# Two bias additions moved from GpSimd to Vector, two score maxima ahead of the roots, the pixel gather ahead of the moments

**Trace summary.** How to read it: one execution, slowest core, us unless ns; L and a number is a source line. 1 busy time by engine, 2 the same in 40 slices (tenths; PEclk the granted TensorE clock), 3 DMA queues, 4 the chain that set the end, 5 groups by cost and what they waited for, 6 DMA issues and landing times. The chain is left out here.

```text
span 3764.6 us, 82608 instructions
## 1 busy us (share of the span) xinstructions
PE 3078.7 (82%) x17928; PEld 1695.3 (45%) x17928; DVE 3086.6 (82%) x11127; ACT 2897.8 (77%) x7558; POOL 2553.2 (68%) x3993
## 2 busy tenths in 40 slices
PE   5888888888888888888888888888888888888755
PEld 2444444444444444444444444444444444444432
DVE  6888889888887988888888888988888898888731
ACT  0544888878887887878878787888888788788877
POOL 2555777777777777767766776776777777777753
PEclk9999999999999999999999999999999999999855
DMA  2111111111111111111111111111111111111000
GB/s 82 45 45 39 49 54 59 55 58 50 54 58 49 62 51 54 58 49 55 59 49 55 58 54 50 59 60 54 55 58 54 50 59 55 56 51 54 23 29 33
DMA packets 64737, 197.81 MB, mean 53 GB/s; under 512 B 11391, under 2 KB 14632, under 8 KB 64168
## 3 DMA queue, kind: packets, MB, share of 16 engines
q1 hardware_dynamic: 53928, 172.76, 14.2%
q0 software_dynamic: 10240, 18.89, 2.0%
HBM read 134.60 MB, written 57.02 MB: 51 GB/s over the span
## 5 line engine op out<-in xcount | busy, mean ns | idle before, releaser
L422 PE MATMUL banks<-wcT,xc 128*128 128x512 f32 x2304 | 1253.9, 648 | 140.2 <-DVE mx L772 97.2
L556 ACT ACTIVATE ffn_hid<-banks 128x384 f16<-128x384 f32 x2304 | 1026.9, 487 | 305.6 <-PE banks L399 281.5
L772 DVE TENSOR_REDUCE mx<-banks 128x1 f32<-128x512 f32 x1152 | 771.9, 684 | 234.9 <-PE banks L422 227.0
L399 PE MATMUL banks<-ffn_xT,w1q 128*128 128x384 bf16 x2304 | 682.4, 349 | 183.0 <-ACT ffn_hid L556 137.6
L1044 POOL TENSOR_TENSOR ffn_f<-ffn_y,b2q 128x864 f16<-128x864 f16 x256 | 469.0, 1832 | 413.9 <-DVE nb L757 320.6
L422 PEld LDWEIGHTS banks<-wcT,xc 128*128 128x128 f32 x2304 | 427.9, 204 | 386.0 <-issue 191.6
L399 PEld LDWEIGHTS banks<-ffn_xT,w1q 128*128 128x128 bf16 x2304 | 229.8, 100 | 800.0 <-ACT ffn_hid L556 589.6
L1047 POOL TENSOR_TENSOR x<-x,ffn_f 128x864 f32<-128x864 f32 (+1 forms) x256 | 473.4, 1849 | 66.3 <-POOL ffn_f L1044 66.3
L863 DVE TENSOR_SCALAR ffn_hid<-ffn_hid,b1q 128x1152 f16<-128x1152 f16 x768 | 415.8, 553 | 123.0 <-ACT ffn_hid L556 123.0
L590 ACT ACTIVATE ffn_x<-x,cols 128x96 fp8e5<-128x96 f32 x1152 | 461.3, 456 | 0.0
L556 ACT ACTIVATE ffn_y<-banks 128x480 f16<-128x480 f32 (+1 forms) x512 | 257.0, 531 | 231.6 <-PE banks L407 229.8
(11 more groups left out here) (147 smaller groups left out, 4452.1 us busy)
## 6 DMA issues: line engine op xcount, KB each, us to landing
xt<-x_tok_in SPq DMA_DIRECT2D x128, 432.0 KB, 3.2
xc<-x_chan_in SPq DMA_DIRECT2D x128, 432.0 KB, 3.6
out_tok<-x SPq DMA_DIRECT2D x128, 432.0 KB
win<-x_tok_in,xrow POOLq DMA_INDIRECT x128, 2.6
wrow<-vector_table,vidx POOLq DMA_INDIRECT x128, 2.7
shift<-shift_in SPq DMA_DIRECT2D x1, 960.0 KB, 5.5
vector_table<-wtab SPq DMA_DIRECT2D x1, 384.0 KB, 2.9
w1raw<-w_in SPq DMA_DIRECT2D x1, 288.0 KB, 5.9
```

The source lines that it names most:

```text
L399: last = pe.matmul(bank[:, 0:GW], w1q[:, ffn.layer, c * P:(c + 1) * P], ffn.xT[:, g * GW:(g + 1) * GW], start=True, stop=True)
L422: last = pe.matmul(ps_score[score_bank(j)], xc[p][:, j, :], wcT[:, :], start=True, stop=True)
L556: return nc.scalar.activation(dst, src, ACT.Copy)
L772: nc.vector.tensor_reduce(mx[p][:, j:j + 1], ps_score[score_bank(j)], AX.X, ALU.max).then_inc(score_taken, 1)
```

**Old kernel.**

| what | value |
|---|---|
| time, median of 3 | 3780.61 us (3771.51 to 3787.35) |
| profiled execution: its time / span | 3767.17 us / 3764.6 us |
| TensorE matmul busy | 3078.7 us (82%) |
| Vector busy | 3086.6 us (82%) |
| ScalarE busy | 2897.8 us (77%) |
| GpSimd busy | 2553.2 us (68%) |
| mean granted TensorE clock | 0.933 |

**Computes.**

```python
x = x + conv0(ln_c(x))            # per 3x3 patch: similarity of 9 pixels with 512 vectors, arg max,
                                  # the winning pixel and vector mixed, a small MLP, fold
t = t + q_acc(q_acc(relu(q_acc(q_acc(q8(ln_t(t)) @ q8(W1)) + q8(b1))) @ q8(W2)) + q8(b2))   # FFN 0, f16 sums
x = x + x_n / (2 + 1e-4 * box5x5(sum_c x_n ** 2)) ** 0.75     # x_n = ln_c(x)
t = t + ffn1(ln_t(t))             # as FFN 0, other weights
```

**Modification.** The f16 bias addition of both FFNs leaves GpSimd's `ffn_output` and becomes `ffn_bias` on Vector, issued after the roots and ahead of `leaky`. The first two score maxima move ahead of the remaining links of the roots. On GpSimd the gather of the pixel comes ahead of the moments.

```diff
+            def ffn_bias(ffn, tile, added):
+                dve.wait_ge(ffn.taken, (tile + 1) * UNITS + 2)
+                wait_past(dve, added, tile)
+                b2 = b2q[:, ffn.layer, :].rearrange("p (o c) -> p o c", o=1).broadcast_to([P, J, C])
+                nc.vector.tensor_tensor(ffn.f[:, :, :], ffn.y[:, :, :], b2, ALU.add).then_inc(ffn.f_ready, 1)
...
                 if k.f3 is not None:
                     mlp_input(k.f3, k.p, between)
+                scores(0, 2)
                 run(between)
-                scores(0, 2)
+                if k.rtail is not None:
+                    ffn_bias(ffn1, k.rtail, x4_ready)
+                if k.tail is not None:
+                    ffn_bias(ffn0, k.tail, x2_ready)
                 if k.f3 is not None:
                     leaky(k.f3)
...
             def ffn_output(ffn, tile, x, dst, ready):
-                pool.wait_ge(ffn.taken, (tile + 1) * UNITS + 2)
-                wait_past(pool, ready, tile)
-                b2 = b2q[:, ffn.layer, :].rearrange("p (o c) -> p o c", o=1).broadcast_to([P, J, C])
-                tt(ffn.f[:, :, :], ffn.y[:, :, :], b2, ALU.add).then_inc(ffn.f_ready, 1)
                 pool.wait_ge(ffn.f_ready, tile + 2)
...
-                if k.stats is not None:
-
-                    moments(k.stats, k.q)
                 if k.f1 is not None:
                     gather_pixel(k.f1, k.p)
+                if k.stats is not None:
+                    moments(k.stats, k.q)
```

More of the change, by code:

```diff
@@ L1141, in body @@
                     tile_columns(k)
+                if k.f1 is not None:
+                    gather_pixel(k.f1, k.p)
                 if k.stats is not None:
                     moments(k.stats, k.q)
-                if k.f1 is not None:
-                    gather_pixel(k.f1, k.p)
             nc.gpsimd.memset(row[:], 0.0)
```

**Effect.** The kernel now needs 7.7% more time.

The changed kernel took 4070.27 us (median of 8, 4064.36 to 4072.45) against 3781.45 us before: ratio 1.0768, 95% interval 1.0746 to 1.0791. The prediction was 4120 us.

What follows compares the result with a forecast made beforehand. It took the step's loop, Vector waiting for GpSimd's moments held behind the pixel gather, as the bound: 3780 + 380 for the order + 190 for additions - 230 regained, about 4120 us, range 3970 to 4220.

Steps and rivals of the forecast that it cites:

- 3.3 us more per step for the order: Vector gets the moments' arguments near 2026.7 in place of 2023.38; 420 us over 128 steps, counted as 380.
- the 4.29 us that the moments took before: GpSimd's moments, beginning near 2022.2 behind row and gather, keep their 4.3 us and end near 2026.5.
- the 1.3 us forecast: On GpSimd, moments begin only after the row and the gather's 1.02 us with some 0.3 us around it.
- the two maxima cannot fill Vector's wait: On Vector, the maxima come after the link of the roots that waits, so cannot fill the 3.3 us per step.
- 190 us for Vector: Two f16 additions gained by Vector ahead of the leaky step, by estimate 0.4 to 1.1 us each; 190 us added.
- 230 as regained: Roughly 1 us of additions and wait regained from Vector's present idle time on TensorE; 230 us taken off.
- GpSimd only waits longer: The bias, 1.83 us twice a step, leaves GpSimd, which only waits longer for it; no gain counted.

**Why the prediction was right, and which terms of it were wrong.**

The main cause of the 289 us is that the pixel gather, put ahead of the moments on GpSimd, has to wait for a row that Vector writes late in the step, and the moments, whose results Vector needs for the next step's first instructions, wait behind it. From the end of the row to the start of the last instruction of the MLP's input it was 2.72 us before and is 4.85 us now. With the gather moved and nothing else of the change the kernel took 4093.94 us against 3777.43; with the old order and the rest of the change kept it took 3712.15.

The forecast, 4120 us for a measured 4070, named this mechanism and placed it: the row comes later than the moments used to begin, GpSimd works in order, and the first instruction of the roots, which needs the moments' results, stands inside the input of the MLP, where Vector stops for it. All of that held. The nearness of the number is in part luck, as the terms show:

- The forecast counted 3.3 us more per step for the order, 420 us in 128 steps, and took 380. The order cost 358 us beside the rest of the change, and 317 us by itself; an ordinary step (one without image-wide work) of the changed kernel is 3.39 us longer than with the order put back. But errors met in that agreement. The delay itself was 2.1 us a step (4.85 us from row to input for 2.72). The forecast carried over the 4.29 us that the moments took before (2018.19 to 2022.48), and that failed: behind the row they took 2.73 us (2166.18 to 2168.91). Partly offsetting this, they began 1.89 us after the row, and not the 1.3 us forecast, because the gather began 0.84 us after it. And the forecast had no term for TensorE's clock. With TensorE kept busy by twelve useless matmuls during its 2.70 us wait, the changed kernel fell from 4070.27 to 3928.96 us, so 141 us of the loss came with the lower clock that the wait brought on. The other 217 us are in the main the longer path, 2.03 us in an ordinary step.
- The forecast held that the two maxima cannot fill Vector's wait, since they come after the link that waits, the first instruction of the roots. Right: with that link taken out of the MLP's input, so that the input is finished and the two maxima run before the wait, 230 us came back (3840.34 us). Part of that, too, is the clock: 32 of 48 ordinary steps then ran at 1.00, and none did in the changed kernel.
- For the moved bias the forecast added 190 us for Vector and took off 230 as regained, a gain of 40 net, and held that GpSimd only waits longer. The 230 does not follow from its own working: the 1 us a step from which it comes gives 128 us in 128 steps, and the sum would have been about 4220, where the stated range ends. GpSimd does wait longer, yet the move by itself was worth 68 us (3709.85 us against 3777.43); on top of the new order, additions and maxima together gave 24 us (4070.27 us against 4093.94). The term of 190 us was near in busy time (145.4 us), and Vector gave half of that back at once: its leaky step, which ran beside GpSimd's f16 addition, fell from 1167 to 568 ns, 77 us in all. Busy time of Vector is almost unchanged (3094.1 us with the addition moved alone, 3086.6 before). Where the gain lies can be said in part. Over the same 96 of 128 steps in the two traces it is 38 us; 16 of them fall in the ordinary steps, of which 43 of 48 hold a clock of 1.00 for 33 before, and 22 in the steps with image-wide work, which no run splits. Why the clock held more often is not shown. TensorE's wait ahead of the MLP's transpose is 0.66 us in many steps of both kernels, and the same wait was followed by a drop in some steps and not in others. With the first link of the roots taken out of the changed kernel's MLP input, where that wait is at most 0.4 us, a third of the ordinary steps still ran at 0.94.
- The moved maxima, with the order put back, cost or gave nothing: 3712.15 us with them, 3709.85 without.

The loss that the order brings splits once more. When the moments waited for the row but the gather came behind them, the kernel took 3881.68 us: 170 us more than with the old order, for waiting for the row, and another 189 us for the gather in front, which starts 0.84 us after the row and holds GpSimd 1.03 us.

The Trainium skill, "Perfetto Trace Analysis", section "DMA Instruction — SWDGE (GPSIMD)", says that the reported time of such a DMA is the writing of its descriptors and not the movement of data. The trace agrees: the gather's row ends after 1.03 us and the moments start 0.02 us later, while the page of the profile gives 2.6 us from issue to landing.

**What to carry to other kernels.**

On an engine that works in order, look up when each operand is written before moving an instruction forward: one that waits for a late result takes everything behind it along, and if what stands behind closes the loop from step to step, the delay is paid in every step. A stall of TensorE can have two prices, the wait and the slower matmuls that follow it; read the granted clock of single steps, since a step with the same work can take 25.5 or 27.2 us. When one change holds several moves, time them alone: here a gain of 65 us lay hidden under a loss of 358.

**What was not expected of the hardware.**

Some operations took about twice as long on Vector or GpSimd while the other ran certain instructions. Vector's leaky step (96 x 384, f32) mostly took 1.2 to 1.3 us beside GpSimd's f16 addition and 0.55 without it. GpSimd's additions of the moments took longer beside Vector's f16 operations. Both are listed by line, in the kernel before:

```profile
L1002 POOL TENSOR_TENSOR mtmp<-st 128x27 f32<-128x27 f32 x133 | 67.7, 509 | 0.0
L845 DVE SCALAR_TENSOR_TENSOR h<-z 96x384 f32<-96x384 f32 x128 | 149.4, 1167 | 45.9 <-ACT z L636 45.6
```

and in the changed one, where Vector mostly waits while the moments run:

```profile
L1013 POOL TENSOR_TENSOR mtmp<-st 128x27 f32<-128x27 f32 x133 | 33.3, 251 | 0.0
L845 DVE SCALAR_TENSOR_TENSOR h<-z 96x384 f32<-96x384 f32 x128 | 72.7, 568 | 3.6 <-ACT z L636 3.4
```

Not every overlap costs this. When the moments waited for the row, one of their operations took its 0.23 us beside a 0.59 us f32 reduction on Vector, as it does while Vector waits.

The Trainium skill, "SBUF — State Buffer", section "SBUF: two separate sides", says that Vector and GpSimd share one pair of ports, which one instruction locks whole while the other blocks, when Vector's instruction is in a two-port mode or has two inputs in SBUF; both halvings agree with that, though no run here shows the lock itself.

The other surprise is the size of the clock's part: adding 1536 matmuls (12 in each of 128 tiles) to a stalled TensorE made the kernel 3.5% faster, 3928.96 for 4070.27 us.
